# Layer 1's convolution joined with its projection, and each layer's first weights loaded during the normalisation before it

## The diff under test

- layernorm gets a list of loads, which the sync engine issues while it runs. Each part now calls the layernorm before it itself (lead), with its first weights. The last layernorm stands alone as before.
- Before layer 1 the plain layernorm makes no transposes, since a second one (RMS) follows, which makes its own. That one now writes x_T.
- The router's weights come padded from the host to 32 columns; before, they were loaded beside a memset to zero in the kernel.
- Before the expert part of layer 1, 22 loads are issued in the layernorm, the last of them the 4 MB of w1; the two other 4 MB loads stay in project_tokens.
- In layer 1 the convolution moves into the projection's block. The jobs are in the order ssm, ssm, gate, gate, bc; the loops are written out; the four narrow matmuls read xn itself and no staged copy. After each batch ScalarE makes the first tap of that batch and the silu of the batch before; VectorE makes the taps of the batch before, in place in hT.

```diff
-def layernorm(nc, keep, tag, want_T=True, rms_T=None, scratch=None, arrived=None):
+def layernorm(nc, keep, tag, want_T=True, rms_T=None, scratch=None, arrived=None, loads=()):
...
         with nc.Block() as block:
+
+            @block.sync
+            def _(sp):
+                for dst, src, sem in loads:
+                    sp.dma_start(dst, src).then_inc(sem, 16)
...
# layer1_attn
-                xn = c3.sb("xn", [P, N])
+                xn = keep.x_T
+                loaded = c3.sem("loaded")
+                lead([
+                    (w_in[:], a["L1_attn_w_in"], loaded), (scale[:], a["L1_attn_norm_scale_col"], loaded),
...
                 layernorm(nc, keep, "l1a", rms_T=xn, scratch=hT[:, 0])
-                staged = c3.sb("staged", [P, 2, GW])
...
-                JOBS = [("gate", 0), ("gate", 1), ("ssm", 0), ("ssm", 1), ("bc", 0)]
+                JOBS = [("ssm", 0), ("ssm", 1), ("gate", 0), ("gate", 1), ("bc", 0)]
...
                     @block.tensor
                     def _(pe):
...
+                        for g in range(NG):
+                            x = xn[:, g * GW:(g + 1) * GW]
+                            for i, (kind, f) in enumerate(JOBS):
+                                n = g * J + i
+                                if n >= 5:
+                                    pe.wait_ge(acc_done, n - 4)
+                                o = cols[kind] + f * P
+                                nc.tensor.matmul(acc[:, n % 5], w_in[:, o:o + P], x, start=True, stop=True).then_inc(acc_ready, 1)
+                            if g >= 2:
+                                pe.wait_ge(tok_done, g - 1)
+                            for j in range(TG):
+                                ins = nc.tensor.matmul(acc_t[:, g % 2, j * TM:(j + 1) * TM], x[:, j * P:(j + 1) * P],
+                                                       w_in[:, O_DT:O_DT + TM], start=True, stop=True)
+                            ins.then_inc(tok_ready, 1)
...
                     @block.scalar
                     def _(act):
...
+                        def begin(b):
+
+                            act.wait_ge(acc_done, (b * 2 + 1) * J + 2)
+                            for f in range(F2):
+                                at = b * s_b + K - 1
+                                nc.scalar.activation(hT[:, f, b * S:(b + 1) * S], ssm[:, f, at:at + S], ACT.Copy,
+                                                     scale=conv_w[:, f, K - 1:K]).then_inc(begun, 1)
+
+                        def light(b):
+                            for f in range(F2):
+                                act.wait_ge(conv_ready, b * F2 + (f + 1))
+                                h = hT[:, f, b * S:(b + 1) * S]
+                                nc.scalar.activation(h, h, ACT.Silu, bias=conv_b[:, f:f + 1]).then_inc(h_ready, 1)
+
+                        for b in range(B):
                             for k in range(2):
+                                take(b * 2 + k)
+                            begin(b)
+                            if b:
+                                light(b - 1)
+                        act.wait_ge(low_ready, 1)
+                        nc.scalar.activation(low[:], low[:], ACT.Exp).then_inc(act_chain, 1)
+                        nc.scalar.activation(a_log[:], a_log[:], ACT.Exp).then_inc(a_ready, 1)
+                        act.wait_ge(act_chain, 1)
+                        nc.scalar.activation(soft[:], low[:], ACT.Ln, bias=keep.ones[:, 0:1]).then_inc(soft_ready, 1)
+                        bring_table(nc, keep, spare, ACT.Silu)
+                        light(B - 1)
...
                     @block.vector
                     def _(dve):
...
+                        for b in range(B):
                             for k in range(2):
...
+                                take_tok(b * 2 + k)
+                                if b:
+                                    taps(b - 1, k)
                         ch = Chain(dve, chain_sem)
...
+                        for f in range(F2):
+                            taps(B - 1, f)
                         dve.wait_ge(soft_ready, 1)
...
# layer0_ffn; the other parts likewise
-        router(nc, keep, "l0f", logits, a["L0_ffn_Wg"], None,
+        route_w, route_in = c.sb("route_w", [P, 32]), c.sem("route_in")
+        lead([(route_w[:], a["L0_ffn_Wg_cols"], route_in)])
+        router(nc, keep, "l0f", logits, route_w, None, (route_in, 16),
...
# sequence_kernel
-                layer(nc, keep, a)
-                layernorm(nc, keep, f"n{n}", want_T=n < len(layers) - 1, arrived=keep.arrived if n == len(layers) - 1 else None)
+                def lead(loads=()):
+
+                    layernorm(nc, keep, f"n{n - 1}", want_T=n != 2, loads=loads)
+
+                layer(nc, keep, a, lead)
+                if n == len(layers) - 1:
+                    layernorm(nc, keep, f"n{n}", want_T=False, arrived=keep.arrived)
```

More of the change, by code:

```diff
@@ L181, in _, with router @@
                         ins.then_inc(flip_ready, 1)
-def router(nc, keep, tag, logits, w_dram, bias_dram, loads, weights_in):
+def router(nc, keep, tag, logits, w, b, held, loads, weights_in):
     CT, E = 32, 8
@@ L213, in _ @@
             def _(pe):
-                pe.wait_ge(w_loaded, 16)
+                pe.wait_ge(w_loaded, w_count)
                 for s in range(HALVES):
@@ L1017, in _, with layer0_ffn @@
                     dve.wait_ge(done, NG)
-def layer0_ffn(nc, keep, a):
+def layer0_ffn(nc, keep, a, lead):
     E, F = 8, 256
@@ L1094, in _ @@
                     def _(pe):
-                        pe.sem_inc(acc_done, 5)
-                        pe.sem_inc(tok_ready, 2)
-                        pe.sem_inc(tok_done, 2)
+                        cols = {"gate": 0, "ssm": O_SSM, "bc": O_B}
                         pe.wait_ge(scaled, 1)
[L1099 to L1113, removed]
@@ L1117, in _ @@
                         bring_table(nc, keep, spare, ACT.Silu)
-                        with act.Fori(0, B) as b:
-                            for k in range(2):
[L1120 to L1132, removed]
+                        act.wait_ge(loaded, 16 * 7)
@@ new lines, in _, with take @@
+                        act.wait_ge(padded, 1)
+                        def take(g):
+                            b, k = divmod(g, 2)
+                            here = slice(g * GW, (g + 1) * GW)
+                            for i, (kind, f) in enumerate(JOBS):
+                                n = g * J + i
+                                act.wait_ge(acc_ready, n + 1)
+                                src = acc[:, n % 5]
+                                if kind == "gate":
+                                    ins = nc.scalar.activation(gate[:, f, here], src, ACT.Silu)
+                                elif kind == "ssm":
+                                    at = b * s_b + PAD + k * GW
+                                    ins = nc.scalar.copy(ssm[:, f, at:at + GW], src)
+                                else:
+                                    nc.scalar.copy(bT[:, here], src[0:DS])
+                                    ins = nc.scalar.copy(cT[:, here], src[DS:2 * DS])
+                                ins.then_inc(acc_done, 1)
@@ L1147, in layer1_attn @@
[L1147 to L1158, removed]
+                        dve.wait_ge(padded, 1)
@@ new lines, in take_tok, with taps @@
+                        def take_tok(g):
+                            dve.wait_ge(tok_ready, g + 1)
+                            nc.vector.tensor_copy(tok[:].rearrange("p t m -> p (t m)")[:, g * TG * TM:(g + 1) * TG * TM],
+                                                  acc_t[:, g % 2, 0:TG * TM]).then_inc(tok_done, 1)
+                        def taps(b, f):
+                            h = hT[:, f, b * S:(b + 1) * S]
+                            for n in range(1, K):
+                                if n == 1:
+                                    dve.wait_ge(begun, b * F2 + (f + 1))
+                                else:
+                                    dve.wait_ge(tapped, (b * F2 + f) * (K - 2) + (n - 1))
+                                at = b * s_b + K - 1 - n
+                                nc.vector.scalar_tensor_tensor(out=h, in0=ssm[:, f, at:at + S], scalar=conv_w[:, f, K - 1 - n:K - n], in1=h,
+                                                               op0=ALU.mult, op1=ALU.add).then_inc(conv_ready if n == K - 1 else tapped, 1)
@@ L1169, in _ @@
                                                                op0=ALU.mult, op1=ALU.mult))
[L1171 to L1175, removed]
-                                    for f in range(F2):
-                                        if n == 1:
-                                            dve.wait_ge(begun, b * F2 + (f + 1))
-                                        else:
-                                            dve.wait_ge(chain_sem, b * (F2 * (K - 2)) + (base + (n - 2) * F2 + f + 1))
```

(96 more changed lines are left out.)

54 lines of the change are left out of this document (25 added, 29 removed).

## The program it belongs to

```python
# layer 1's mixer
xn = x * jax.lax.rsqrt(jnp.mean(x * x, axis=-1, keepdims=True) + EPS) * norm_scale
proj = xn @ w_in
gate = proj[..., :D_INNER]
ssm_in = proj[..., D_INNER:2 * D_INNER]
dt_raw = proj[..., 2 * D_INNER:2 * D_INNER + N_HEADS]
...
xp = jnp.pad(ssm_in, ((0, 0), (D_CONV - 1, 0), (0, 0)))
conv = conv_bias + sum((conv_weight[k] * xp[:, k:k + T, :] for k in range(D_CONV)))
h = jax.nn.silu(conv)
dt = jax.nn.softplus(dt_raw + dt_bias)
A = -jnp.exp(A_log)
A_bar = jnp.exp(A[None, None, :] * dt)
...
y = y * jax.nn.silu(gate)
y = y @ w_out
return residual + y
```

## The kernel as it stood

| what | us |
|---|---|
| median of 3 runs | 2784.01 |
| profiled execution | 2779.26 |
| its span | 2777.5 |
| TensorE busy | 2213.6 |
| VectorE busy | 1798.2 |
| ScalarE busy | 1351.0 |
| VectorE's wait for layer 1's weights (l1a_dt_bias) | 7.8 |
| TensorE's wait for the router weights of layer 3 | 5.2 |
| TensorE's wait for the value weights of layer 2 | 3.86 |
| ScalarE's wait for the parameters of layer 3's scan | 3.17 |
| layernorm block between layer 1's two parts, 1370 to 1387 us | 17.0 |

### Profiler output for the unedited kernel

One profiled execution on the slowest core, in us unless ns is written; L12 is line 12 of the kernel. 1 busy time (PEld: TensorE's weight loads), 2 busy tenths in 40 slices (PEclk: granted clock), 3 DMA queues, 4 the chain that ended last, 5 costly groups with the idle time before them and its releaser, 6 DMA issues. The chain is left out here.

```text
span 2777.5 us, 62401 instructions
## 1 busy us (share of the span) xinstructions
PE 2213.6 (80%) x20701; PEld 1255.2 (45%) x20702; DVE 1798.2 (65%) x3493; ACT 1351.0 (49%) x2490; POOL 569.7 (21%) x876
## 2 busy tenths in 40 slices
PE   5999999999967996669767689999994898453362
PEld 2333333333345775346545455555552565332242
DVE  7999999999963335279823967777775333584602
ACT  4688888888832333632322357777772232201021
POOL 2222222222200000026300012222222202130073
PEclk8899999999988998859988999999996999775576
DMA  4111111111111000000050010000004111003034
GB/s 145 32 34 34 33 34 34 33 34 33 34 44 31 0 0 0 7 1 0 0 193 31 1 25 19 19 19 19 15 16 141 34 38 39 18 0 91 3 44 80
DMA packets 101768, 97.61 MB, mean 35 GB/s; under 512 B 15568, under 2 KB 76476, under 8 KB 101436
## 3 DMA queue, kind: packets, MB, share of 16 engines
q1 hardware_dynamic: 94012, 88.13, 11.0%
q0 software_dynamic: 7680, 8.53, 1.8%
HBM read 63.71 MB, written 24.53 MB: 32 GB/s over the span
## 5 line engine op out<-in xcount | busy, mean ns | idle before, releaser
L930 DVE TENSOR_REDUCE l0h_negmax<-l0h_s 128x1 f32<-128x1024 f32 x528 | 633.3, 1221 | 43.1 <-PE l0h_s L847 16.1
L917 ACT ACTIVATE l0h_pT<-l0h_s 128x512 f32<-128x512 f32 x1024 | 555.7, 595 | 153.2 <-PE l0h_s L855 153.1
L2202 DVE TENSOR_REDUCE l2a_negmax<-l2a_sc 128x1 f32<-128x1024 f32 x256 | 309.8, 1215 | 135.0 <-PE l2a_sc L2104 135.0
L2182 ACT ACTIVATE l2a_pT<-l2a_sc,l2a_negmax 128x1024 f32<-128x1024 f32 x256 | 285.4, 1115 | 112.1 <-DVE l2a_negmax L2202 112.1
L855 PE MATMUL l0h_s<-l0h_qs,l0h_ks 112*32 112x512 bf16 x4096 | 336.4, 389 | 0.0
L866 PE MATMUL l0h_mix<-l0h_pT,l0h_vs 128*32 128x256 f32 x4096 | 311.5, 380 | 0.0
L2104 PE MATMUL l2a_sc<-l2a_qT,l2a_kT 64*128 64x512 f32 x512 | 254.4, 615 | 1.8 <-issue 1.8
L2104 PE MATMUL l2a_sc<-l2a_qT,l2a_kX 64*128 64x512 f32 x512 | 252.6, 615 | 0.0
L847 PE MATMUL l0h_s<-l0h_ks,l0h_qs 32*128 32x512 bf16 x1056 | 208.9, 393 | 15.7 <-PEq L840 8.5
L816 POOL TENSOR_TENSOR l0h_qs<-l0h_diag,l0h_mcut 16x1024 bf16<-16x1024 bf16 x65 | 138.4, 2128 | 293.2 <-DVE l0h_mcut L940 293.2
L855 PEld LDWEIGHTS l0h_s<-l0h_qs,l0h_ks 112*32 112x32 bf16 x4096 | 99.7, 93 | 180.2 <-ACT l0h_pT L917 106.1
(11 more groups left out here) (669 smaller groups left out, 3500.2 us busy)
## 6 DMA issues: line engine op xcount, KB each, us to landing
l0h_qs<-l_query_parts SPq DMA_DIRECT2D x402, 32.0 KB
l2a_kX<-l2a_kT SPq DMA_DIRECT2D x64, 128.0 KB
l0h_ks<-l_key_parts SPq DMA_DIRECT2D x268, 16.0 KB
l0h_ks<-l_key_parts SPq DMA_DIRECT2D x134, 32.0 KB
l1f_w<-in_L_ffn_e_W SPq DMA_DIRECT2D x1, 4096.0 KB
l1f_wg<-in_L_ffn_e_Wg SPq DMA_DIRECT2D x1, 4096.0 KB
l_query_parts<-l0p_parts SPq DMA_DIRECT2D x8, 384.0 KB, 3.4
l_key_parts<-l0p_parts SPq DMA_DIRECT2D x8, 384.0 KB, 4.0
```

Source lines behind the costliest of these rows:

```text
L917: nc.scalar.activation(pT[:, t % TR, o * GW:(o + 1) * GW], s2[:, o], ACT.Exp, scale=INV).then_inc(exp_done, 1)
L930: nc.vector.tensor_reduce(negmax[:, q, 0, t:t + 1], s1[:, t % 2], AX.X, ALU.max, negate=True).then_inc(max_done, 1)
L2182: nc.scalar.activation(pT[:, kt % RING], sc[:, slot], ACT.Exp, bias=negmax[:, slot:slot + 1], accum_out=total[:, kt % RING:kt % RING + 1]) ...
L2202: nc.vector.tensor_reduce(negmax[:, slot:slot + 1], sc[:, slot], AX.X, ALU.max, negate=True).then_inc(max_done, 1)
```

## Expected

It took layer 1's joined stage as bound by TensorE, with a tail behind the last matmul, and the boundaries by waits for loads: 2784 - 22 - 35 = 2727, taken as 2729 us, range 2714 to 2748.

## Timing with the edit

Faster: a run takes 2.4% less time than it did.

The kernel after takes 2716.5 us, the median of 4 runs (2715.12 to 2726.65), against 2782.95 us for the kernel before (4 runs, 2779.9 to 2786.52). The ratio is 0.9764, 95% interval 0.9746 to 0.9781: 66.5 us less. The profiled execution took 2715.12 us and its span is 2713.4, so the two traces differ by 64.1 us. The predicted 2729 us had the direction and the two sources; the gain was underestimated.

What follows compares the result with a forecast made beforehand.

Steps and rivals of the forecast that it cites:

- the two sources: Layer 1's joined projection and convolution, 22 us less, and loads no longer waited for at layer boundaries, together 35 us.
- The joined stage: Layer 1's projection and convolution: 60 us instead of 82, 22 us less, from 44.6 + 14 + 1.
- losses in the loops: Unrolled loops and ScalarE's order may return a little; the forecast was therefore set at 2729 instead of 2727 us.
- VectorE's taps fit under the projection: Layer 1's joined stage: for three of the four batches the taps were to fit under the projection.
- The terms given for the tail: Behind layer 1's last projection matmul: ScalarE's first tap 2.3, batch 2's taps 3.8, batch 3's six taps 7.7, silu 1.1; about 14 us.
- The loads of layer 1's expert part: Waits for loads behind layer 1's normalisation: about 9.6 us of the 13.49 to go, and 4.3 from the value weights.
- The second term: Value weights in layer 1's expert part: loading them early was to give 4.3 us, from a TensorE wait of 5.78.
- The routers: Waits for weights at the three routers, said to give 1.7, 2.9 and 3.5 us.
- The way to end slower: Layer 2's attention, 475 us at clock 1.00: a clock of 0.87 would add about 70 us, kernel 2797; chance of slower 0.02.

## Afterwards

### Why the prediction was right, and where it fell short

**The main cause.** The kernel became 66.5 us faster because waits went, not work. The early loads, with the layernorms moved and one set of transposes left out, gave 35.5 us when they were the only part of the change (2748.54 us against 2784.09 beside them); the joined projection and convolution alone gave 24.4 (2759.69 us). No run separates the loads from the moved layernorms and the dropped transposes in all layers; in layer 1's expert part, putting the loads alone back cost 12.5 us.

The two parts add up to 59.9 us and not to 66.5; by their medians this gap is within the noise, but the traces show two places where the whole gained more than its parts, both through TensorE's clock. The scan of layer 1 took 157.9 us, against 163.4 before, 163.0 with the join alone and 168.1 with the loads alone. The joined stage took 59.3 us to the scan's first matmul with the loads and 61.7 without them, since without them TensorE had a clock of 0.76 in its first 10 us instead of 1.00, and was busy 44.53 us instead of 42.12. Without them it also waited 7.25 us ahead of the stage instead of 1.59; that this wait set the clock is not shown, as with the loads alone the wait was 1.90 us and the clock 0.83.

The prediction said 57 us, less 2 for losses in the loops, and 2729 in all; 2716.5 lies at the lower end of its range of 2714 to 2748. What it missed lies in the 5.5 us of the scan, in the size of one load term and in small differences at the other boundaries.

**The joined stage** was said to take 60 us instead of 82, bound by TensorE, with about 14 us left behind the last matmul. It took 58.3 from the first matmul to the start of the scan's block, and 14.1 were left. The claim that VectorE's taps fit under the projection is right as well: TensorE waited for ScalarE 0.97 us twice in the whole stage. The written-out loops cost nothing that the trace shows; the 2 us added for them were not needed. The mechanism was right, and the closeness of the two figures is partly luck. The projection took 44.2 us, near the 44.6 said, because two differences cancel: TensorE was busy 42.12 us and not 43.4, as the clock in its first 10 us was 1.00 instead of 0.82, and it stood idle for 2.1. The terms given for the tail (2.3, 3.8, 7.7 and 1.1) add up to 14.9 and not 14, and the first of them is not in the chain: VectorE began the 3.9 us of taps of batch 2's second half at 1158.28 us, beside ScalarE's first taps of batch 3 (1158.16 to 1160.35). Then came 0.5 us of the time step's operations, 7.8 of the last six taps and 1.15 of the silu, and 0.5 to the next block.

**The loads of layer 1's expert part** were said to give 9.6 us at the first block and 4.3 at the value projection. By the traces the first gave 9.8 (from the norm's statistics to the first issue of the value projection's block, 31.2 us before and 21.4 after), so its size was right. The block of the value projection gave 8.2 (19.4 and 11.2 us), nearly twice what was said. The whole part gave 16.4, and with all 22 loads put back behind the boundary the kernel took 2728.98 us, 12.5 more. The second term rested on a wait that did not set the end. TensorE waited 5.78 us for a bias in the kernel before, yet the block could not end before the sync engine had issued three loads of 4 MB, the last of which held it for more than 10 us. With only w1's load put back, and the value weights still early, the step from the value to the key projection went from 11.2 to 17.9 us. In the block of the kernel before it was 19.4 from the first issue to the next projection, against 17.9 with w1's load put back, so the early value weights by themselves gave 1.5 us, and taking one of three big loads out of that block 6.7. The prediction mis-sized this term because it read the wait of the compute engine and not the one that ended last.

**The routers** were said to give 1.7, 2.9 and 3.5 us. Measured from the norm's statistics to the softmax's first instruction they gave 4.3, 2.6 and 2.8. Two things are in this. While TensorE waited for the weights, its clock fell: in the kernel before layer 2's 16 router matmuls ran at 0.50 and took 3.64 us, in the kernel after 1.92.

```profile
2102.32 3.64 PE L219 MATMUL l2frt_acc<-x_T,l2frt_w 128*32 128x512 f32 x16 [4.66 <-DMA l2frt_w<-in_L_ffn_router_w]
```

And in layer 3 the block's end is held by the issue of its other transfers (in the kernel after the last of these issues ends at 2471.90 us and the softmax starts at 2472.34): the block takes 18.4 us before and 16.3 after, although the first matmul came 4.1 us earlier after the norm's statistics.

**The missing term: the clock in layer 1's scan.** The prediction gave the scan no term, and it took 5.5 us less. The scan starts at half clock after TensorE's idle time and stays there for a while with TensorE fully busy: 29 us in the kernel before, 13 in the kernel after. Keeping TensorE busy with unused matmuls in the kernel before shortened the scan from 163.4 to 158.2 us and the kernel's median from 2784.09 to 2776.36 us, with nothing else changed; over eight traces the scan's length goes with the time that it ran at 0.50, from 155.4 us for 3 to 168.1 for 37. So the clock is the cause of the length. What sets the moment at which the clock returns was not settled. The first guess, that it follows from the idle time ahead (40 us before, 15 after), fell: the join alone has the same 15 us and its scan ran 28 us at half clock and took 163.0; the loads alone have 39 and ran 37 us. The moment repeated in the three traces whose program ahead is the same, three times 157.9 us, and moved where something earlier was changed. Whether it also moves between executions of one kernel is open, and so the 5.5 us cannot be counted on. The Trainium skill, page TensorE: Matmul & The Clock Gate, section The HAM clock gate, says that the throttled state is the default and that activity releases it. By that rule the traces agree in part: the clock is at 0.50 behind each idle stretch of 15 to 40 us and at 1.00 where matmuls filled it, but in the scan a TensorE that was busy 13.1 to 14.0 of every 14 us stayed at 0.50 for 13 to 37 us.

**The way to end slower** was a fall of the clock in layer 2's attention, since less idle time stands before it. It did not come: 0.99 over 475.5 us, against 1.00 before.

### What to carry to other kernels

In a program of blocks a block ends with its slowest engine, and the engine that issues the loads is one of them. Before an early load is priced by the wait of the engine that needed it, see whether that block would have ended any sooner; here a wait of 5.78 us was worth 1.5, and a 4 MB load for which no engine was seen to wait was worth 6.7. Two stages with different busiest engines are worth joining when both are long, and the price can be read off the rows: the longer stage plus the tail of the last batch (44.2 + 14.1 us here). After a stretch in which TensorE idles, price the stage behind it by the granted clock, which can stay at half for tens of microseconds of full work, and expect a few microseconds of change in stages that the diff does not touch.

### What had not been expected of the hardware

- The issue of a 4 MB load held the sync engine for 0.4 us as the first of its kind, 1.4 to 6.2 us as the second and 10.5 to 12.0 as the third where three came within 7 us, while small loads took 0.3 to 0.5 us each. With the first one 11 us ahead, in the kernel after, the two others took 0.38 and 4.15 us.
- Within the first 20 us of the scan a TensorE that had been kept busy ahead of it lost its clock for some time all the same: 0.88 over 14 us in the kernel after with unused matmuls added, 0.71 and 0.80 over twice 14 us in the kernel before with them. In the scan's first 14 us TensorE was busy 11.55 us in both.
- After an idle stretch of 39 us TensorE ran at 0.50 for 37 us of the scan, with TensorE busy 13.12, 14.00 and 14.00 us of its first three stretches of 14 us.
